# A mixture-of-experts stage: shared groups, row norms, roots and finishing steps put in another order

## The edit

The roots of tiles 16 to 31 are taken between the fourth and the fifth scatter. Those tiles are normed on ScalarE between the first four shared groups, and no longer ahead of all of them. The shared experts of groups 0 to 4 run ahead of the blocks, those of groups 5 to 7 behind them (all eight groups' normed rows are turned ahead of the blocks, into a larger buffer). GpSimd finishes groups 0 to 3 (negated mean, root, shift) between the gathers of group 6 and those of group 7, and groups 4 to 7 at the end.

```diff
@@ -2411,6 +2412,7 @@
     FAR = -3.0e38
     AHEAD = 5
     BEHIND = 8
+    FIRST = 5
     with ExitStack() as ctx:
         def sb(n, shape, dt=F32):
             return ctx.enter_context(nc.sbuf_tensor("ex_" + n, shape, dt))
@@ -2431,7 +2433,7 @@
         rows = room[:, :].rearrange("p (t c r) -> p t c r", c=2, r=ROW)
         back = room[:, 0:TILES * 2 * D].rearrange("p (t c d) -> p t c d", c=2, d=D)
         raw_t = sb("raw_t", [P, GN])
-        normed_t = sb("normed_t", [P, 2, GN])
+        normed_t = sb("normed_t", [P, 2 + GROUPS - FIRST, GN])
         shared_w1 = sb("shared_w1", [P, SHARED, EH])
         shared_h = sb("shared_h", [P, 2, SC, GN])
         ones = sb("ones", [P, P])
@@ -2497,6 +2499,9 @@
             if k >= SLOTS_IN:
                 engine.wait_ge(y_sent[k % SLOTS_IN], 16 * (k // SLOTS_IN))
 
+        def turned_in(g):
+            return g % 2 if g < FIRST else 2 + g - FIRST
+
         def own(parts, k):
             h = int(k >= STARTS[1])
             k -= STARTS[h]
@@ -2537,32 +2542,12 @@
             for h in range(2):
                 nc.gpsimd.memset(resets[h][:, :, 0:1], 0.0).then_inc(ready, 1)
             credit(pool, tail.floored)
-            for q in range(GROUPS // 2):
+            def root(q):
                 pool.wait_ge(meaned, q + 1)
                 s = slice(8 * q, 8 * q + 8)
                 nc.gpsimd.tensor_tensor(rnorm[:, s], mean_sq[:, s], W["minus_half"][:, 0:8], ALU.pow).then_inc(rooted, 1)
-            pool.wait_ge(landed["places"], 32)
-            for h, (m, n) in enumerate(HALVES):
-                pool.wait_ge(normed, n)
-                pool.wait_ge(gates_ready, h + 1)
-                for c in range(2):
-                    pool.wait_ge(placed_done, 2 * h + c + 1)
-                    for j in range(m, n):
-                        nc.gpsimd.indirect_dma_start(
-                            out=sorted_rows[h], out_offset=bass.IndirectOffsetOnAxis(ap=place[:, c, j:j + 1], axis=0),
-                            in_=rows[:, j, c, :], in_offset=None, bounds_check=HALF_SLOTS[h] * P - 1, oob_is_err=False)\
-                            .then_inc(scattered[h], 16)
-            for h, (m, n) in enumerate(HALVES):
-                pool.wait_ge(scattered[h], 16 * 2 * (n - m))
-            for h, (m, n) in enumerate(HALVES):
-                all_sent(pool, h)
-                for j in range(m, n):
-                    for c in range(2):
-                        nc.gpsimd.indirect_dma_start(
-                            out=back[:, j, c, :], out_offset=None, in_=results[h],
-                            in_offset=bass.IndirectOffsetOnAxis(ap=place[:, c, j:j + 1], axis=0),
-                            bounds_check=HALF_SLOTS[h] * P - 1, oob_is_err=False).then_inc(back_landed[j // GT], 16)
-            for g in range(GROUPS):
+
+            def finish(g):
                 pool.wait_ge(tail.aggregated.sem, tail.aggregated.now(g, 1))
                 nc.gpsimd.tensor_tensor(minus_mean[:, g, :], W["zeros"][:, 0:GT], tail.moments[:, :, 0], ALU.subtract)\
                     .then_inc(negated, 1)
@@ -2576,6 +2561,40 @@
                 nc.gpsimd.tensor_tensor(shift[:, g, :], minus_mean[:, g, :], rstd[:, g, :], ALU.mult)\
                     .then_inc(shift_ready, 1)
 
+            root(0)
+            root(1)
+            pool.wait_ge(landed["places"], 32)
+            for h, (m, n) in enumerate(HALVES):
+                pool.wait_ge(normed, n)
+                pool.wait_ge(gates_ready, h + 1)
+                for c in range(2):
+                    pool.wait_ge(placed_done, 2 * h + c + 1)
+                    for j in range(m, n):
+                        if h == 0 and c == 0 and j == GT:
+                            root(2)
+                            root(3)
+                        nc.gpsimd.indirect_dma_start(
+                            out=sorted_rows[h], out_offset=bass.IndirectOffsetOnAxis(ap=place[:, c, j:j + 1], axis=0),
+                            in_=rows[:, j, c, :], in_offset=None, bounds_check=HALF_SLOTS[h] * P - 1, oob_is_err=False)\
+                            .then_inc(scattered[h], 16)
+            for h, (m, n) in enumerate(HALVES):
+                pool.wait_ge(scattered[h], 16 * 2 * (n - m))
+            for h, (m, n) in enumerate(HALVES):
+                if h:
+                    pool.wait_ge(turned, GROUPS)
+                all_sent(pool, h)
+                for j in range(m, n):
+                    for c in range(2):
+                        nc.gpsimd.indirect_dma_start(
+                            out=back[:, j, c, :], out_offset=None, in_=results[h],
+                            in_offset=bass.IndirectOffsetOnAxis(ap=place[:, c, j:j + 1], axis=0),
+                            bounds_check=HALF_SLOTS[h] * P - 1, oob_is_err=False).then_inc(back_landed[j // GT], 16)
+                    if j == TILES - GT - 1:
+                        for g in range(GROUPS // 2):
+                            finish(g)
+            for g in range(GROUPS // 2, GROUPS):
+                finish(g)
+
         @block.tensor
         def _(pe):
             def turn_raw():
@@ -2611,7 +2630,7 @@
                     n = SC * g + i
                     if n >= 2:
                         pe.wait_ge(silu_done, n - 1)
-                    pe.matmul(p_h[n % 2][:, :], shared_w1[:, i // HC, (i % HC) * P:(i % HC + 1) * P], normed_t[:, g % 2, :],
+                    pe.matmul(p_h[n % 2][:, :], shared_w1[:, i // HC, (i % HC) * P:(i % HC + 1) * P], normed_t[:, turned_in(g), :],
                               start=True, stop=True).then_inc(up_done, 1)
 
             def shared_down(g):
@@ -2666,15 +2685,17 @@
             count(0)
             pe.wait_ge(shared_scaled, 1)
             shared_up(0)
-            for g in range(GROUPS):
-                if g + 1 < GROUPS:
+            for g in range(FIRST):
+                if g + 1 < FIRST:
                     shared_up(g + 1)
-                if g + 2 < GROUPS:
-                    turn_normed(g + 2)
+                turn_normed(g + 2)
                 shared_down(g)
                 if g == 1:
                     count(1)
-            pe.wait_ge(added, GROUPS)
+            for g in range(FIRST + 2, GROUPS):
+                turn_normed(g)
+            pe.wait_ge(added, FIRST)
+            pe.wait_ge(turned_ready, GROUPS)
             turn_x(0)
             turn_x(1)
             up(0)
@@ -2688,9 +2709,14 @@
                     up(k + 2)
             pe.wait_ge(x_ready, SLOT_TILES)
             pe.wait_ge(h_ready, SLOT_TILES)
+            pe.wait_ge(y_ready, SLOT_TILES)
+            shared_up(FIRST)
+            for g in range(FIRST, GROUPS):
+                if g + 1 < GROUPS:
+                    shared_up(g + 1)
+                shared_down(g)
+            pe.wait_ge(added, GROUPS)
             for g in range(GROUPS):
-                if g == GROUPS - 2:
-                    pe.wait_ge(y_ready, SLOT_TILES)
                 begin_sum(g)
             for g in range(GROUPS):
                 sum_up(g)
@@ -2714,9 +2740,9 @@
 
             def normed_copy(g):
                 act.wait_ge(turned, g + 1)
-                if g >= 2:
+                if 2 <= g < FIRST:
                     act.wait_ge(up_done, SC * (g - 1))
-                nc.scalar.activation(normed_t[:, g % 2, :], p_x[g % 2][:, :], ACT.Copy).then_inc(turned_ready, 1)
+                nc.scalar.activation(normed_t[:, turned_in(g), :], p_x[g % 2][:, :], ACT.Copy).then_inc(turned_ready, 1)
 
             def shared_silu(g):
                 if g >= 2:
@@ -2760,22 +2786,26 @@
             normed_copy(1)
             for j in range(4 * GT, TILES):
                 square(j)
-            for j in range(4 * GT, TILES):
-                normalise(j)
             shared_silu(0)
-            for g in range(GROUPS):
-                if g + 1 < GROUPS:
+            for g in range(FIRST):
+                if g + 1 < FIRST:
                     shared_silu(g + 1)
-                if g + 2 < GROUPS:
-                    normed_copy(g + 2)
+                normed_copy(g + 2)
+                if g < 4:
+                    for j in range((4 + g) * GT, (5 + g) * GT):
+                        normalise(j)
                 if g == 1:
                     exponentials(1)
+            for g in range(FIRST + 2, GROUPS):
+                normed_copy(g)
             silu(0)
             silu(1)
             for k in range(SLOT_TILES):
                 gate_rows(k)
                 if k + 2 < SLOT_TILES:
                     silu(k + 2)
+            for g in range(FIRST, GROUPS):
+                shared_silu(g)
             for g in range(GROUPS):
                 act.wait_ge(shift_ready, g + 1)
                 for j in range(GT):
@@ -2896,15 +2926,15 @@
             mean_squares(1)
             weigh(0)
             find_places(0)
+            mean_squares(2)
+            mean_squares(3)
             dve.wait_ge(logits_in, 1)
             route(1)
-            mean_squares(2)
```

(5 more changed lines are left out.)

## What the kernel has to compute

```python
def _ffn(xn, rw, W1, W2):
    ms = jnp.mean(xn * xn, axis=-1, keepdims=True)
    h = xn * jax.lax.rsqrt(ms + RMS_EPS) * rw
    return jax.nn.silu(h @ W1) @ W2

gates = jax.nn.softmax(xf @ router_w, axis=-1)
...
# the two highest of 14 gates are kept and normed to a sum of 1 (masked)
routed = jax.vmap(lambda rw_, W1_, W2_: _ffn(xf, rw_, W1_, W2_))(rms_w, w1, w2)
routed_out = jnp.einsum('end,ne->nd', routed, masked)
...
# shared: the sum of _ffn over the 2 shared experts
return (routed_out + shared).reshape(B, T, D)
...
x = _layernorm(x + _L1_ffn_ref(x, ...), axis=-1)
```

## Where the time went without the edit

| | |
|---|---|
| median of 3 runs | 1360.49 us (1359.65 to 1361.26) |
| profiled execution: time, span of the core | 1359.93 us, 1358.2 us |
| busy share of the span: PE / DVE / ACT / POOL | 85% / 64% / 63% / 41% |
| chain that ended last, by line: PE L2640, PE L2649, PE L2624, PE L2614, POOL L2561 | 3%, 3%, 2%, 2%, 2% |
| POOL DMA_INDIRECT L2551 (scatters) | x64, mean 984 ns, one each 1.28 us, from 1120.1 to 1202.3 us |
| POOL DMA_INDIRECT L2561 (gathers) | x64, mean 1002 ns, one each 1.30 us; the first half from 1247.7, the second from 1294.2 to 1335.6 us |
| ACT before its norms of tiles 16 to 31 (L2712) | 7.11 us idle, waiting for POOL ex_rnorm L2543 |
| expert blocks (PE L2632, L2640, L2649) | one each 1.0 us |
| finishes (POOL L2567 to L2576) | one each 1.66 us, from 1336.0 to 1349.0 us |

### Its profile

The page is one execution under the profiler, slowest core; times in us unless marked ns, Lnnn a source line. Parts: engine busy times, 40 slices in busy tenths (PEclk is TensorE's granted clock), DMA queues, the critical chain, the costliest instruction groups (busy, mean ns, idle before and its releaser), DMA issues. The chain is left out here.

```text
span 1358.2 us, 30997 instructions
## 1 busy us (share of the span) xinstructions
PE 1153.7 (85%) x10168; PEld 823.8 (61%) x10168; DVE 865.8 (64%) x2309; ACT 855.1 (63%) x1942; POOL 559.2 (41%) x778
## 2 busy tenths in 40 slices
PE   2788899997999999999998999977788737989952
PEld 1556567766555555555554677756777625789920
DVE  3687588887566666666663777876978562167702
ACT  2666576664877777777775666646787665357703
POOL 2333354444222222322321354435655427732766
PEclk9899999998999999999999999989999858989985
DMA  9900000000000000000000000000000001245612
GB/s 306 159 1 1 8 14 15 12 12 2 1 0 0 0 0 0 0 0 0 0 0 0 7 0 0 0 9 9 17 13 17 1 1 51 69 110 134 173 50 82
DMA packets 60631, 43.25 MB, mean 32 GB/s; under 512 B 5888, under 2 KB 56320, under 8 KB 60416
## 3 DMA queue, kind: packets, MB, share of 16 engines
q1 hardware_dynamic: 56160, 32.84, 10.0%
q0 software_dynamic: 4096, 8.43, 2.1%
q10 hardware_dynamic: 288, 0.92, 0.2%
HBM read 24.00 MB, written 18.17 MB: 31 GB/s over the span
## 5 line engine op out<-in xcount | busy, mean ns | idle before, releaser
L1251 ACT ACTIVATE sm_hidden<-sm_p_h 128x1024 f32<-128x1024 f32 x128 | 124.3, 1024 | 105.5 <-PE sm_p_h L1344 104.1
L1354 PE MATMUL sm_p_g<-sm_hidden,sm_combine_t 128*64 128x512 f32 x512 | 124.1, 605 | 1.1 <-ACT sm_hidden L1251 1.1
L953 DVE TENSOR_REDUCE at_neg_max<-at_p_s 128x16 f32<-128x1024 f32 x64 | 78.3, 1224 | 47.6 <-PE at_p_s L797 47.5
L2561 POOL DMA_INDIRECT ex_rows<-results,ex_place x64 | 64.1, 1002 | 69.2 <-DMA results<-ex_y_out 45.4
L726 POOL TENSOR_TENSOR at_centred<-at_tail_total,at_tail_moments 128x256 f32<-128x256 f32 x32 | 19.6, 613 | 170.0 <-DVE at_tail_moments L112 170.0
L913 ACT ACTIVATE at_probs_t<-at_p_pt 128x512 f32<-128x512 f32 x128 | 69.5, 594 | 22.4 <-PE at_p_pt L808 21.7
L1157 POOL TENSOR_TENSOR sm_rnorm<-sm_floor_ssq,minus_half 128x1 f32<-128x1 f32 x32 | 17.6, 549 | 156.4 <-DVE sm_floor_ssq L1431 156.4
L959 DVE TENSOR_TENSOR at_shifted<-at_p_s,at_neg_max 128x1024 f32<-128x1024 f32 x64 | 78.1, 1221 | 3.7
L797 PE MATMUL at_p_s<-at_spread_k,at_spread_q 64*128 64x256 f32 x512 | 72.6, 402 | 1.1 <-POOL at_spread_k L709 1.1
L808 PE MATMUL at_p_pt<-pack,at_probs 128*128 128x128 f32 x512 | 70.3, 281 | 2.9 <-ACT at_probs L906 1.5
L2551 POOL DMA_INDIRECT sorted_rows<-ex_rows,ex_place x64 | 63.0, 984 | 19.4 <-issue 19.1
(11 more groups left out here) (343 smaller groups left out, 3411.4 us busy)
## 6 DMA issues: line engine op xcount, KB each, us to landing
sorted_rows<-zeros SPq DMA_DIRECT2D x2, 2902.5 KB, 33.1
ex_x_in<-sorted_rows SPq DMA_DIRECT2D x90, 64.5 KB, 2.0
results<-ex_y_out SPq DMA_DIRECT2D x90, 64.0 KB
ew<-w SPq DMA_DIRECT2D x1, 2048.0 KB, 13.9
at_c_in<-ctx SPq DMA_DIRECT2D x16, 128.0 KB
cr_c_in<-ctx SPq DMA_DIRECT2D x16, 128.0 KB, 2.1
out<-X SPq DMA_DIRECT2D x8, 256.0 KB, 2.3
pack<-weights SPq DMA_DIRECT2D x1, 1875.5 KB, 11.0
```

The lines of the kernel that those rows point to most:

```text
L953: nc.vector.tensor_reduce(neg_max[:, p, :], p_s[p][:, :, :, :, :].rearrange("p h b j k -> p (h b j) k"), AX_X, ALU.max, negate=True).then_ ...
L1251: nc.scalar.activation(hidden[:, c, :, :].rearrange("p b h -> p (b h)"), p_h[c % 2][:, :, :].rearrange("p b h -> p (b h)"), ACT.Gelu).then ...
L1354: last = pe.matmul(p_g[rows(b), :], combine_t[:, par, c, rows(b)], hidden[:, c, b, :], start=(c == 0), stop=(c == C - 1))
L2561: nc.gpsimd.indirect_dma_start(out=back[:, j, c, :], out_offset=None, in_=results[h], in_offset=bass.IndirectOffsetOnAxis(ap=place[:, c, j ...
```

## Timing with the edit

The kernel now needs 2.4% less time.

The changed kernel took 1327.64 us in the median of 4 runs (1324.24 to 1330.36), beside 1360.18 us for the kernel before (1359.65 to 1361.26). The ratio is 0.976, with a 95% interval of 0.973 to 0.979.

A forecast was written before the change was run, and what follows sets the result against it. Bound in turn by GpSimd's roots and scatters, TensorE's shared groups, 90 expert blocks, and GpSimd alone at the end. -35.4 us ahead of the blocks and +2.5 at the end gave -33: 1360.5 becomes 1328 us, range 1321 to 1337.

The forecast's parts named there:

- What was ahead of the blocks: Ahead of the expert blocks: the first block moves from 1193.9 to about 1158.5 us, -35.4 us.
- ScalarE's wait for the late roots and its norms of 16 tiles: Ahead of the first silu: 7.1 us of standing and 6.49 us of norms leave the path; shared groups start 13.6 us sooner.
- Three shared groups ahead of the blocks: Ahead of the blocks: three of eight groups, 22.8 us, go behind them; about 1 us returns for the trailing transposes.
- The norms between shared groups: On ScalarE ahead of the blocks: the norms fit its idle time under 7.6 us of TensorE work per group.
- The blocks keep their pace: 90 expert blocks at about 1.0 us each stay as fast, so the second gathers begin 35 us sooner too.
- The strongest way to lose: Block loads and stores collide with scatters beside them: 35 blocks at 2 us instead of 1 bring 1363 us; slower, chance 0.02.
- The shared work behind the blocks: Behind the blocks: 22.8 us of shared work on TensorE stay hidden under 24 gathers (31 us).
- The end: GpSimd's tail: four finishes before the last eight gathers cost 6.6 plus about 1 us; 8.3 instead of 13.4 us follow; loss about 2.5.
- the scatters' slack: First half's 32 scatters, 1.28 us apart with 3.3 us of roots inside, end near 1153 us, just ahead of the first block.

## Review

### Why the prediction was right

It forecast 1328 us, 33 us less than before, and the kernel took 1327.64 us. That the two agree within half a us is luck: the same kernel run again took 1325.99 us, its single times lie between 1320.8 and 1331.1 us, and the changed stage alone became 32.0 us shorter in one profile and 33.4 us in the other. What held is the mechanism, by its terms. Here the stage's start is GpSimd's first memset of the expert stage, and the second gathers are those of the second half's results. Point by point:

- **What was ahead of the blocks.** The main cause of the gain is that the first expert block starts 35.5 us sooner after the stage's start (66.2 us instead of 101.7), where 35.4 was forecast. Two terms make it. ScalarE's wait for the late roots and its norms of 16 tiles ahead of the first silu were put at 13.6 us. With these roots and norms put back there, and VectorE's means of those tiles put back behind the routing of the second half, the first block came 13.6 us later and the kernel took 1338.5 us, beside 1326.0 us for the changed one. Three shared groups ahead of the blocks were put at 22.8 us less about 1 us of trailing transposes. With all eight groups ahead, the first block came 22.0 us later and the kernel took 1347.0 us. The two add to 35.6 us, against the 35.5 us of both together, so they hardly overlap.
- **The norms between shared groups are free.** ScalarE's rows show it: a set of four norms takes 1.70 us in a pause that was 3.85 us before, and 2.27 us of the pause are left. The first row is from before, the others are from after.

```profile
1139.52 0.60 ACT L2727 ACTIVATE ex_shared_h<-ex_p 128x512 f32<-128x512 f32 x1 [3.85 <-PE ex_p L2614]
...
1123.79 1.70 ACT L2738 ACTIVATE ex_rows<-X,ex_rnorm 128x256 f32<-128x256 f32 x4
1127.76 0.60 ACT L2753 ACTIVATE ex_shared_h<-ex_p 128x512 f32<-128x512 f32 x1 [2.27 <-PE ex_p L2633]
```

  With all eight groups ahead and the norms between them, the first silu to the first block took 67.9 us, beside 67.8 us before. The norm is a Copy amid Silus, and no table load stands between the last two rows. The Trainium skill, "ScalarE: Activation LUTs", section "Table sets: the hidden batching unit", says that cheap functions such as copy appear in every table set; the trace agrees. The loads of 1.28 us come only where the exponentials interrupt the silus.
- **The blocks keep their pace beside the scatters.** The strongest way to lose was that blocks and scatters would collide. The stretch from the first block to the second gathers took 100.3 us before and 101.7 and 100.3 us in two profiles of the changed kernel, though nearly all of the second half's scatters now run under it. TensorE's waits for block loads (matmuls and weight loads) grew, from 3.0 us in all to 8.8 and 7.5 us, but 3.5 and 3.6 us of these stand ahead of the first block. Against before, the collision cost 1.4 us at most. Against the kernel with all eight groups ahead, where the scatters had ended 15 us after the first block started, it is 2.3 and 0.9 us (99.4 us there). The forecast put it at nothing; whether the scatters make these few us is not shown.
- **The shared work behind the blocks stays hidden, but only just.** The prediction set 22.8 us of shared work against 31 us of gathers, which looks like 8 us to spare. It left out that TensorE's first part of the sums, 7.13 us, and then the first group's sum and moments stand between that work and the first finish. VectorE had the first group's moments ready at 1292.19 us, and GpSimd came to its first finish at 1292.98 us:

```profile
1291.91 0.28 DVE L2961 BATCH_NORM_AGGREGATE ex_tail_moments<-ex_tail_stats 128x2 f32<-128x6 f32 x3
...
1292.98 0.21 POOL L2552 TENSOR_TENSOR ex_minus_mean<-zeros,ex_tail_moments 128x4 f32<-128x4 f32 x1
```

  So 0.8 us was to spare. With a fourth group behind the blocks, 7.6 us more, GpSimd stood 6.5 us for these moments.
- **The end.** The finishes put between the gathers were forecast as a loss of about 2.5 us: 7.6 us ahead of the last eight gathers, against a last shift 8.3 us after the last gather instead of 13.4. Measured are 7.1 us, and 8.5 instead of 13.4 us. With all finishes put back behind the gathers this part of the kernel was 2.2 us shorter, and the time was 1324.5 beside 1326.0 us, a difference inside the spread of the times. The last 8.5 us are the landing of the last gather and what follows from it. GpSimd's row of that gather is 1.00 us long, while the chain shows 2.54 us from its start to its landing. The Trainium skill, "Perfetto Trace Analysis", section "DMA Instruction — SWDGE (GPSIMD)", says that the profiled end of such an instruction is the end of descriptor generation and not of the data movement; the trace agrees by those 2.54 us.
- **A step that was off: the scatters' slack.** The prediction had the first half's scatters end near 1153 us, well enough ahead of a first block near 1158.5 us. Counted from the stage's start, that is an end at 60.7 us. GpSimd's last scatter of that half ended 61.8 us in; the first scatter had waited for its places until 1111.19 us and took 1.74 us. Then come two steps that the prediction had no term for: the scatter's landing, 63.1 us in (1157.2 us), and only behind it the first block load, whose rows TensorE could turn 65.5 us in:

```profile
1159.59 0.48 PE L2651 MATMUL ex_p<-pack,ex_x_in 128*128 128x128 f32 x2 [3.50 <-DMA ex_x_in<-sorted_rows]
```

  The 3.50 us of idle time cost almost nothing. Behind its last addition of a shared group VectorE prepares the weights of four blocks, and the chain of waits of this profile goes over these to the first block, 66.2 us in. In the kernel with all finishes behind the gathers, whose code ahead of the blocks is the same, it goes over the last scatter and the load, with the first block 66.7 us in. So this lane now reaches the first block together with the shared groups: with the late roots ahead of all scatters the first block came 2.6 us later, and with a fourth shared group moved away it came no sooner (66.5 us), TensorE waiting 10.8 us for its load. The miss had almost no price here because the tie was just kept, but it is one reason why a further group would not have paid; the other is the 0.8 us above. That kernel took 1332.4 us.

### What to carry to other kernels

Work that another engine needs late, but that stands in program order ahead of a long serial stretch, is worth its full length when it is moved under an idle pause or behind the stretch. Count both sides: it is paid back only up to the time that the engine at the end (here GpSimd, 31 us of gathers) is busy anyway, less what else has to follow the moved work in that time (here the sums, which left 0.8 us), and only until the next lane reaches the same point. Splitting a tail of small steps between the items of a queue that is itself the bound adds their length to the queue, and gives back only what the last item no longer has to wait.

### What the runs showed of the hardware

Identical code on one core took from 1320.8 to 1331.1 us in the changed kernel's eight times. The kernel before lay within 1.6 us in its first four, but between 1355.1 and 1364.8 us in 14 later ones. In the profiles the difference lies ahead of the changed stage: the expert stage began at 1090.6 to 1096.7 us in eight of them, with the same code ahead of it, and the stage's own lengths, block stretch aside, repeated to 0.5 us where the code was the same. TensorE's clock in the first 200 us goes with a part of it: the granted clock is 0.92 there in the profile whose stage began last (the changed kernel run again), and 0.97 in one that began 6 us sooner (all eight groups ahead), and the dense layer that follows starts at 343.4 and 339.6 us in them. It is not the whole: two other profiles with 0.94 in that window began the stage 3.6 us apart (1094.13 and 1090.56 us). What sets the clock differently in runs of one program, and what makes the rest, stays open. The rows of the two, in this order (columns: window, length, busy us and count of PE, PEld, DVE, ACT, POOL, granted clock, DMA share, GB/s):

```profile
0.00:200.00 200.00, 149.53 (x1021) 103.18 (x1022) 131.24 (x357) 113.82 (x345) 69.94 (x82) 0.92 0.40 83
```

```profile
0.00:200.00 200.00, 147.87 (x1106) 103.14 (x1108) 136.04 (x361) 116.95 (x352) 73.73 (x86) 0.97 0.40 83
```
